# Eight token tiles in flight in the first stage in place of four, in an attention and FFN kernel on eight cores

### What is the reference?

```python
def attn(tokens, norm_w, Wq, Wkv, Wout, Wg):      # 16 heads of 64, causal
    x = rmsnorm(tokens, norm_w)
    q, (k, v) = x @ Wq, split(x @ Wkv)
    a = softmax(causal(q @ k.T * 64 ** -0.5))
    out = sigmoid(x @ Wg) * (a @ v)
    return out @ Wout
def ffn(x, w_gate, w_up, w_down):                 # int32 weights, hidden 3072, scale 1/127
    return (silu(x @ wg.T) * (x @ wu.T)) @ wd.T

x = tokens
x = x + layernorm(attn(layernorm(x), ...))
x = x + layernorm(ffn(layernorm(x), ...))
```

### What does the change do?

`xt` gets eight buffers and eight load semaphores. Tiles 4 to 7 are loaded without a wait, tile t from 8 on when tile t - 8 has been normalised. Weight unit 3 (the gate's) is loaded behind tile 7, and units 4 to 6 (the second group's weights), which were loaded between tiles 26 and 31, behind the last x tile. The larger `xt` moves `xn` onto the memory of `wout`, so GpSimd's first conversion of Wout waits until all 32 tiles have been transposed.

```diff
-        x_ld = [sem(f"x_ld{k}") for k in range(4)]
+        x_ld = [sem(f"x_ld{k}") for k in range(8)]
...
-        xt = sb(ph1, "xt", [128, 4, D], F32)
+        xt = sb(ph1, "xt", [128, 8, D], F32)
         xn = sb(ph1, "xn", [128, 4, D], BF16)
...
             for t in range(1, 4):
                 sp.dma_start(out=xt[:, t, :], in_=x_tile(t)).then_inc(x_ld[t], 16)
-            for u in range(4):
+            for u in range(3):
                 load_unit(u)
             for t in range(4, NTILE):
-                sp.wait_ge(xn_ok, t - 3)
-                sp.dma_start(out=xt[:, t % 4, :], in_=x_tile(t)).then_inc(x_ld[t % 4], 16)
-                if t >= 26 and t % 2 == 0:
-                    load_unit(4 + (t - 26) // 2)
+                if t >= 8:
+                    sp.wait_ge(xn_ok, t - 7)
+                sp.dma_start(out=xt[:, t % 8, :], in_=x_tile(t)).then_inc(x_ld[t % 8], 16)
+                if t == 7:
+                    load_unit(3)
+            for u in range(4, NFIRST_UNITS):
+                load_unit(u)
...
                 elif what[0] == "wo":
+                    if what[1] == 0:
+                        p.wait_ge(tp_ok, NTILE)
                     p.tensor_copy(wout[:, what[1], :], src).then_inc(w_cv, 1)
...
-                    a.activation(out=xn[:, t % 4, :], in_=xt[:, t % 4, :], func=AF.Identity,
+                    a.activation(out=xn[:, t % 4, :], in_=xt[:, t % 8, :], func=AF.Identity,
...
-                    v.wait_ge(x_ld[t % 4], 16 * (t // 4 + 1))
+                    v.wait_ge(x_ld[t % 8], 16 * (t // 8 + 1))
                     for hf in range(2):
                         i = v.bn_stats(bst[:, 2 * k + hf, :],
-                                       xt[:, t % 4, hf * 512:(hf + 1) * 512])
+                                       xt[:, t % 8, hf * 512:(hf + 1) * 512])
```

### What did one profiled run look like?

One profiled execution on the slowest core, in us unless ns is written; L12 is line 12 of the kernel. 1 busy time (PEld: TensorE's weight loads), 2 busy tenths in 40 slices (PEclk: granted clock), 3 DMA queues, 4 the chain that ended last, 5 costly groups with the idle time before them and its releaser, 6 DMA issues.

```text
span 1446.5 us, 32720 instructions; the slowest of 8 cores (1436.9 to 1446.5 us)
## 1 busy us (share of the span) xinstructions
PE 1258.3 (87%) x12672; PEld 719.6 (50%) x12672; DVE 498.8 (34%) x1045; ACT 732.9 (51%) x842; POOL 170.2 (12%) x127
## 2 busy tenths in 40 slices
PE   1656998989989899899987767699989989998997
PEld 1434565565756657566664333344434444443443
DVE  4554435334252432533332166411221131222212
ACT  3433786777878688787789644311121121112111
POOL 1003403113031220400000043100000000000000
PEclk9777999999999999999999999999999999999999
DMA  5548824518054260700000222844134314413411
GB/s 167 172 134 242 250 65 137 171 29 248 34 176 133 81 228 2 244 21 2 2 2 2 89 88 88 260 147 146 44 126 151 102 57 162 152 53 117 148 57 58
DMA packets 52245, 165.92 MB, mean 115 GB/s; under 512 B 5760, under 2 KB 6016, under 8 KB 52096
## 3 DMA queue, kind: packets, MB, share of 16 engines
q1 hardware_dynamic: 52096, 163.83, 35.6%
HBM read 136.55 MB, written 27.26 MB: 113 GB/s over the span
## 4 chain that ended last, share of the span: by engine, by line
PE 67%; ACT 11%; issue 7%; DVE 6%; DMA 6%; POOL 2%; SPq 1%; ACTq 0%; DVEq 0%; POOLq 0%
PE psA L557 22%; PE psB L579 11%; PE psB L416 9%; PE psA L460 9%; ACT pt L624 7%; PE psB L489 7%; PE psB L406 7%; DMA xt<-x 4%; POOL x L371 2%; DVE pt L766 2%; ACT xn L600 1%; DVE bst_sb L813 1%; DMA gu<-gub 1%; ACT ybuf L641 1%; DVE bst_sb L695 1%
## 5 line engine op out<-in xcount | busy, mean ns | idle before, releaser
L624 ACT ACTIVATE pt<-psA 128x1024 bf16<-128x1024 f32 x576 | 528.0, 978 | 140.2 <-PE psA L460 138.4
L557 PE MATMUL psA<-x2t,gu 128*128 128x512 bf16 x1536 | 339.0, 383 | 18.5 <-DVE hT L857 13.7
L557 PEld LDWEIGHTS psA<-x2t,gu 128*128 128x128 bf16 x1536 | 151.2, 99 | 204.8 <-issue 28.5
L416 PE MATMUL psB<-xatt,wsl 128*128 128x512 bf16 x768 | 205.9, 400 | 28.5 <-DVE kt L718 26.5
L460 PE MATMUL psA<-qt,kt 64*128 64x256 bf16 (+1 forms) x2304 | 198.7, 269 | 36.5 <-ACT pt L624 31.2
L489 PE MATMUL psB<-vg,pt 128*128 128x65 bf16 x4352 | 187.9, 194 | 17.7 <-DVE pt L766 17.5
L489 PEld LDWEIGHTS psB<-vg,pt 128*128 128x128 bf16 x4352 | 170.4, 98 | 61.3 <-issue 27.1
L672 ACT ACTIVATE sil<-psA 128x512 bf16<-128x512 f32 x96 | 57.0, 598 | 256.0 <-PE psA L557 255.9
L579 PE MATMUL psB<-wd,hT 128*128 128x512 bf16 x768 | 166.4, 379 | 0.0
L857 DVE TENSOR_TENSOR hT<-sil,psA 128x512 bf16<-128x512 bf16 x96 | 65.7, 687 | 282.0 <-ACT sil L672 281.9
L406 PE MATMUL psB<-wsl,xatt 128*128 128x128 bf16 x2048 | 132.5, 219 | 0.0
(11 more groups left out here) (55 smaller groups left out, 577.0 us busy)
## 6 DMA issues: line engine op xcount, KB each, us to landing
gu<-gub SPq DMA_DIRECT2D x96, 512.0 KB, 3.8
xt<-x SPq DMA_DIRECT2D x32, 512.0 KB, 6.3
stage<-wqkv SPq DMA_DIRECT2D x24, 512.0 KB, 6.0
stage<-wgate SPq DMA_DIRECT2D x24, 512.0 KB, 6.1
stage<-wup SPq DMA_DIRECT2D x24, 512.0 KB, 5.7
gub<-wbf SPq DMA_DIRECT2D x48, 256.0 KB, 4.6
stage<-wdown SPq DMA_DIRECT2D x24, 512.0 KB, 5.7
xres<-x SPq DMA_DIRECT2D x16, 512.0 KB, 3.7
```

The lines of the kernel that those rows point to most:

```text
L416: i = t.matmul(bank, w, rhs, start=(dc == 0), stop=(dc == DC - 1))
L557: m = t.matmul(psA[:, 2 * (n % 2) + w, :], gu[:, n % 4, w, dc, :], x2t[:, dc, c * 512:(c + 1) * 512], start=(dc == 0), stop=(dc == DC - 1))
L624: a.activation(out=dst, in_=src, func=AF.Exp, scale=0.125).then_inc(exp_ok, 1)
```

### How long did it take before?

| | |
|---|---|
| median of 3 runs | 1450.46 us (1446.91 to 1594.39) |
| profiled execution | 1448.05 us, span of its slowest core 1446.5 us |
| busy share of PE, ACT, DVE, POOL | 87%, 51%, 34%, 12% |
| first x tile read by VectorE | 5.62 us |
| square roots of the blocks, start | 16.50, 32.19, 46.48, 61.09, 75.87, 90.54, 107.63, 126.54 us |
| first exponential of attention | 147.24 us |
| PE busy in 60:80 us and 180:200 us | 11.93 and 19.29 us, granted clock 0.67 and 1.00 |
| DMA in 60:80 us and 160:180 us | 108 and 271 GB/s |
| x loads, issue to landing, median | 6.3 us |

### What was expected?

The first stage was taken to be bound by the four-buffer x round trip, neither TensorE nor bandwidth. Savings of 8 and 26.6 us, less 2 us, made about 33 us: forecast 1417 us, range 1408 to 1432 us.

### What happened to the run time?

The kernel now needs 3.1% less time.

The kernel took 1403.14 us, median of 4 runs (1401.68 to 1554.43), against 1449.06 us before: a ratio of 0.9685, 95% interval 0.9662 to 0.9707, or about 46 us less. The forecast was 1417 us, from 1408 to 1432 us. A few runs of several kernels lie some 12 to 150 us higher; the medians count them, the ratios leave them out.

The account below looks back on a forecast made before the run.

Parts of the forecast that it names:

- The main cause: First stage: an x buffer is refilled only after ScalarE normalises its tile, so VectorE waits 40.4 us for x.
- all later work starts from the first stage's end and moves with it: After the first stage: everything later shifts earlier by what that stage saves, about 33 us.
- The rival: First attention group, about 70 us: clock at 0.67 adds 35 us, about 1452 us; within 2% had chance 0.28.
- the later Wout conversion costs nothing: Conversion of about 21 us runs into the first attention group; no cost, as Wout is read after all eight groups.
- the size of the sum: First stage: total predicted saving of about 33 us, below the 40.4 us bound.
- the first two blocks: First two four-tile blocks of the first stage: estimated to gain 8 us.
- the next five: Blocks from third to last square root: 80.1 us falls to 53.5 us, saving 26.6 us.
- 2 us taken off: First-stage x loads: 2 us given back because loads come in bursts on eight cores.
- The blocks with a q piece: Every second first-stage block: wait for TensorE's q projection and its copy stay, 3.9 us more, about 13.1 us each.
- the blocks without q: Other first-stage blocks: each costs only VectorE's own chain, 9.1 us in place of 14.61 us.
- The bound: First stage, 20 to 155 us: VectorE's 40.4 us of waiting for x, taken as the ceiling on the saving.

### Why the prediction had the right cause and too small a gain

The forecast was 1417 us, from 1408 to 1432 us, and the kernel took 1403.14 us, below that range.

**The main cause.** VectorE takes the statistics of four tiles, and with four x buffers the next four could be loaded only when ScalarE had normalised these. VectorE stood still for 40.4 us between 20 and 155 us, waiting for x; with eight buffers this is 1.2 us (on the slowest core of each; 32.3 to 40.4 us and 1.1 to 3.7 us over the eight cores). The kernel gained 46 us (ratio 0.9685, 0.9662 to 0.9707), and the first exponential of attention came 45.2 us earlier, at 102.07 us in place of 147.24 us. Eight buffers alone, with the weight loads in their old order, took 1409.36 us, 40 of the 46 us; the new order alone, with four buffers, took 1444.52 us, 4 us; six buffers took 1419.55 us, with 14.9 us of waiting for x left. The Trainium skill has the sign to look for in "Perfetto Trace Analysis", section "Identifying Performance Opportunities": the same gap coming back again and again on the engine that should be busy can mean that there is not enough memory for the next tile, the count of buffers. The trace of the kernel before agrees: a wait of VectorE for x in each of the blocks, and a distance of 14.3 to 15.7 us between the square roots of the first six.

**That all later work starts from the first stage's end and moves with it: right.** From the first exponential to the end took 1299.3 us before and 1298.0 us after. The rival, a lower clock in the first attention group through denser work ahead of it, did not come: the granted clock was 1.00 in every stretch from 100 to 180 us on the slowest core, and 0.96 to 1.00 over these 80 us on the eight cores. The rival had been priced at the 0.67 of the kernel before between 60 and 80 us, but that stretch was not dense: TensorE was busy for 11.93 of the 20 us. In the kernel after it was busy for 16.48 us there, and the clock was 0.84.

```profile
60.00:80.00 20.00, 16.48 (x188) 11.85 (x185) 16.77 (x38) 13.80 (x15) 0.77 (x1) 0.84 0.90 264
...
100.00:120.00 20.00, 16.73 (x223) 9.88 (x221) 13.36 (x24) 15.74 (x18) 11.65 (x9) 1.00 0.77 238
120.00:140.00 20.00, 19.55 (x246) 11.25 (x240) 6.99 (x18) 15.80 (x18) 7.28 (x7) 1.00 0.87 279
140.00:160.00 20.00, 19.24 (x304) 13.11 (x301) 5.58 (x12) 16.23 (x18) 3.12 (x3) 1.00 0.53 168
160.00:180.00 20.00, 19.45 (x366) 15.96 (x365) 4.99 (x11) 16.48 (x18) 0.00 (x0) 1.00 0.01 3
```

These are stretches of the kernel after: from:to, length, the busy time of PE, PEld, DVE, ACT and POOL, the granted clock of TensorE, the share of DMA and its GB/s.

**That the later Wout conversion costs nothing: right.** With `xn` on other memory, so that Wout is converted without the wait, the kernel took 1404.74 us (ratio 0.9699, 0.9683 to 0.9714), no less. GpSimd converted the eight units from 91.00 to 107.65 us, long before TensorE first reads Wout at 774.5 us.

**The step that failed is the size of the sum, in four terms, all to the same side.** It came to 33 us (8 us for the first two blocks, 26.6 us for the next five, 2 us taken off), and the stage gave 45.

1. The first two blocks were put at 8 us without a row behind it, and gave 12.9 us (17.04 us from the first to the third square root, in place of 29.98 us). Tiles 4 to 7 are now asked for at 7.43 us, where the first of them had to wait until 20.16 us; VectorE took all their statistics from 20.06 us on in one go. VectorE evacuates no projected piece yet between the second and the third square root, so the chain that had been priced at 9.1 us took 7.9 us there. With eight buffers and the old order the second square root came at 32.25 us in place of 25.84 us: this is where the order of the weight loads matters, through the load of unit 3, which waits for a conversion and held up tile 4.
2. The blocks with a q piece were priced with the wait for q seen before, 3.23 us, and this was said to stay. It fell to 2.09, 1.10 and 1.46 us (the third lies behind the last square root). The two such blocks between the third and the last square root took 11.6 and 11.1 us in place of 13.1 us; together with the blocks without q (9.2, 8.8 and 8.8 us for the 9.1 us forecast) that is 3.9 us. The cause is TensorE's clock. In the kernel before, TensorE had idled for 7.42 us before the q projection, the granted clock was 0.50 (1.2 GHz), and the eight products took 3.57 us. In the kernel after it had idled for 1.99 us, the clock stood at 0.75 on the mean of 46 to 48 us, and they took 2.43 us, and the next 1.89 us at the full 2.4 GHz. The first row is of the kernel before, the others of the kernel after:

```profile
63.98 3.57 PE L416 MATMUL psB<-xatt,wsl 128*128 128x512 bf16 x8 [7.42 <-DVE kt L718]
```
```profile
45.80 2.43 PE L421 MATMUL psB<-xatt,wsl 128*128 128x512 bf16 x8 [1.99 <-DVE kt L723]
...
66.25 1.89 PE L421 MATMUL psB<-xatt,wsl 128*128 128x512 bf16 x8
```

Filling the idle time of the kernel before with products that nobody reads made q take 1.89 us and the wait 1.54 us, without any other change. From the start of VectorE's copy of the k piece to that of the q piece it was then 2.82 us in place of 4.51 us, and in the kernel after it was 3.37, 2.82 and 2.81 us, so the faster products account for the whole of the shorter wait. The Trainium skill tells of the same pattern in "TensorE: Matmul & The Clock Gate", section "HAM oscillation — how this bites in real kernels": a kernel whose TensorE waits for DMA in every round starts each round at half the clock. The trace of the kernel before agrees, with one step between: TensorE waited for VectorE, which had waited for x, and its q products took 3.57, 3.54 and 3.57 us, after gaps of 7.42, 6.86 and 12.21 us.
3. Two us were taken off for bursts of loads that collide on eight cores. There was hardly anything to take off. Between 20 and 40 us the core moved 286 GB/s at a DMA share of 0.96, and VectorE waited 1.2 us for x, in the second block; from the third square root to the last it did not wait for x at all.
4. The stretch from the last square root to the first exponential was not in the sum. It also has a wait for q, 3.22 us before and 1.46 us after, and gave 1.9 us.

**The bound was not one.** The 40.4 us that VectorE waited for x were used as the most that the change could give. But a wait that goes also lets TensorE idle less, and so raises its clock. 40.4 - 1.2 = 39.2 us came from x, and 9.65 - 4.65 = 5.0 us from the three waits for q (3.23 + 3.20 + 3.22 us before, 2.09 + 1.10 + 1.46 us after): 44.2 of the 45.2 us. In the kernel before, a shorter q gained little, as VectorE then waited for x: with q at 1.89 us it took 2.3 us less (ratio 0.9984, 0.9969 to 0.9999). With eight buffers the q time is on the path: with its products issued twice the first exponential came 8.4 us later, and the kernel took 1412.43 us (ratio 0.9726, 0.9708 to 0.9743).

**The slowest core gained the most.** The sum was worked out on the core that was slowest before. The first exponential came 46.4 us earlier on that core (147.24 to 100.89 us) and 35.8 us earlier on the one that had been fastest (138.13 to 102.30 us), and the time of the kernel is that of the slowest. With four buffers the eight cores lay 9.1 us apart at this point, with eight buffers 1.5 us.

### What carries over to other kernels?

When an engine waits for the load of a block in every block, and the load is issued only by the release of the same block's buffers, count what one block costs the engine without those waits, and give it buffers for a whole second block; six of eight buffers brought 29 of 46 us. Then read the other waits of the chain again at the clock that TensorE will have when it idles less, and don't carry over their old lengths. And see that no load with a wait of its own stands in the queue ahead of those that fill the new buffers: here one such load was worth 6 us.

### What did the runs show of the hardware that was not expected?

Idle gaps of a few us inside a block were enough to halve TensorE's clock. In the kernel before its products ended at 56.56 us, the granted clock was 0.81 on the mean of 58 to 60 us and 0.50 from 60 us on, and the eight products of q from 63.98 us took 3.57 us, against 1.89 us at 1.00. With 26 products as filler over 5.78 us, which ended at most 1.5 us ahead of q, they took 1.89 us. The gap could also be short: in the kernel after TensorE idled from 55.24 to 57.09 us, the granted clock was 0.81 on the mean of 56 to 58 us and 0.50 from 58 to 64 us.

Eight cores that all load x at once reached 274 to 296 GB/s each between 20 and 40 us, at a DMA share of 0.89 to 0.96 (159 to 180 GB/s in the kernel before), and on the slowest core the median time from issue to landing rose only from 6.3 to 6.5 us when twice as many x loads could be in flight.
